# Reordered tails of the last attention block, the time mixing and the last projection of a two-layer decoder kernel

### Which function is being tuned?

```python
x = layernorm(x + L1_attn(x))       # 16 heads of 128: softmax(q k^T / sqrt(128)) v, times wo, plus bo
x = layernorm(x + wkv(x, ctx))      # k = x, v = ctx
x = layernorm(x + L1_ffn(x))

def step(carry, kv_t):              # wkv: one token, w = -exp(time_decay), u = time_first
    aa, bb, pp = carry
    ww = u + kt
    q = maximum(pp, ww)
    e1, e2 = exp(pp - q), exp(ww - q)
    y_t = (e1 * aa + e2 * vt) / (e1 * bb + e2)
    q2 = maximum(pp + w, kt)
    e1b, e2b = exp(pp + w - q2), exp(kt - q2)
    return (e1b * aa + e2b * vt, e1b * bb + e2b, q2), y_t

def L1_ffn(x):
    base_out = x @ W_base.T + b_base
    expert = argmax(x @ router_W.T)             # 1 of 8
    return base_out + 2.0 * (x @ A[expert].T) @ Bw[expert]
```

### What does the change do?

Attention: the value projection of sequence 0 moves in front of the first two query/key projections and starts once that sequence's transposed tokens are there; two of three `keep_clock` matmuls ahead of it go. In the tail of the last two heads ScalarE's and VectorE's high and low parts are put in another order, `output` of head N-3 moves in front of the last weighing of the values, and the last head's output is split so that the four products which need no low part of the head run first. Time mixing: the running maxima are scanned by sequence, the sequence that is normed first ahead; the matmuls of the keys go in front of those that wait for the maxima; the second denominator's product moves from VectorE to GpSimd, which lets both reciprocals follow each other; the residual is added in front of the second denominator's sum, and banks are exchanged for it. Seven of the nine `keep_clock` matmuls in this stage go. Projection: both residuals are added while the tokens are turned (the one `keep_clock` matmul there goes), and `base` of sequence 1 moves in front of the second transposition of the routed part.

```diff
--- before.py
+++ after.py
@@ -101,7 +101,7 @@
     var_eps = m.sb("ln_var_eps", [P, B])
     rstd = m.sb("ln_rstd", [P, B])
     xT_ps = [bank[6], bank[7]]
-    sum_ps = [[bank[i][:, 0:D] for i in pair] for pair in ((3, 2), (4, 5), (6, 7), (6, 7), (0, 1), (4, 5))]
+    sum_ps = [[bank[i][:, 0:D] for i in pair] for pair in ((3, 2), (4, 5), (6, 7), (6, 7), (4, 1), (0, 5))]
     stats_done = m.sem("ln_stats_done")
     moments_done = m.sem("ln_moments_done")
     eps_done = m.sem("ln_eps_done")
@@ -1279,11 +1279,13 @@

     def act_last(act):

-        for k in range(N - 2, N):
-            exponentials(act, k)
-            o_high(act, k)
-        for k in range(N - 3, N):
-            head_high(act, k)
+        exponentials(act, N - 2)
+        o_high(act, N - 2)
+        exponentials(act, N - 1)
+        head_high(act, N - 3)
+        o_high(act, N - 1)
+        head_high(act, N - 2)
+        head_high(act, N - 1)

     def greatest(dve, k):
         dve.wait_ge(scored, k + 1)
@@ -1327,12 +1329,12 @@
         greatest(dve, k + 1)
         invert(dve, k)
         o_multiply(dve, k + 1)
-        o_low(dve, k)
         values_read(dve, k + 1)
         invert(dve, k + 1)
         turned_read(dve, k)
         head_low(dve, k - 1)
         turned_read(dve, k + 1)
+        o_low(dve, k)
         head_low(dve, k)
         o_low(dve, k + 1)
         head_low(dve, k + 1)
@@ -1349,7 +1351,7 @@
                             (lambda: pe.wait_ge(ln["lo_done"], ln["lows"](s + 1))) if k == a == 0 else None)
         last.then_inc(projected, 1)

-    def project_values(pe, i):
+    def project_values(pe, i, wait_low=None):
         if not inside(i):
             return
         c, b = divmod(i, B)
@@ -1358,13 +1360,14 @@
             pe.wait_ge(v_done, i)
         halves(nc, v_ps[:, b * V2:(b + 1) * V2],
                [lambda dt: XTh[:, dt, tokens(b)], lambda dt: XTl[:, dt, tokens(b)]],
-               [lambda dt: wv_hi[:, c % 2, dt, :], lambda dt: wv_lo[:, c % 2, dt, :]], DT).then_inc(v_projected, 1)
+               [lambda dt: wv_hi[:, c % 2, dt, :], lambda dt: wv_lo[:, c % 2, dt, :]], DT, wait_low).then_inc(v_projected, 1)

     def pe_first(pe):
+        pe.wait_ge(ln["hi_done"], s * B + 1)
+        project_values(pe, 0, lambda: pe.wait_ge(ln["lo_done"], ln["lows"](s) + 1))
         pe.wait_ge(ln["hi_done"], (s + 1) * B)
         project(pe, 0)
         project(pe, 1)
-        project_values(pe, 0)
         pe.wait_ge(bo_done, 2)
         for b in range(B):
             ln["residual"](out_ps[b][:, 0:D], b)
@@ -1404,10 +1407,24 @@
             terms = ((head_hi, o_hi), (head_hi, o_lo), (head_lo, o_hi))
             for at, (hd, o) in enumerate(terms):
                 last = nc.tensor.matmul(out_ps[b][:, 0:D], hd[:, k % RING, tokens(b)], o[:, k % RING, :],
-                                        start=False, stop=(k == N - 1 and at == 2))
-
-            if b == B - 1 or k == N - 1:
+                                        start=False, stop=False)
+
+            if b == B - 1:
                 last.then_inc(multiplied, 1)
+
+    def output_last(pe):
+
+        k = N - 1
+        pe.wait_ge(hi_done, k + 1)
+        pe.wait_ge(olo_done, k + 1)
+        for b in range(B):
+            for o in (o_hi, o_lo):
+                nc.tensor.matmul(out_ps[b][:, 0:D], head_hi[:, k % RING, tokens(b)], o[:, k % RING, :],
+                                 start=False, stop=False)
+        pe.wait_ge(lo_done, k + 1)
+        for b in range(B):
+            nc.tensor.matmul(out_ps[b][:, 0:D], head_lo[:, k % RING, tokens(b)], o_hi[:, k % RING, :],
+                             start=False, stop=True).then_inc(multiplied, 1)

     def pe(pe, k):

@@ -1433,10 +1450,10 @@
         turn(pe, k)
         turn(pe, k + 1)
         weigh_values(pe, k)
+        output(pe, k - 1)
         weigh_values(pe, k + 1)
-        output(pe, k - 1)
         output(pe, k)
-        output(pe, k + 1)
+        output_last(pe)

...
@@ -1481,7 +1498,7 @@
     den = place(DT, B, T)
     den_inv = place(DT, B, T)
     y = place(DT, B, T)
-    y_ps = [bank[0], bank[1]]
+    y_ps = [bank[4], bank[1]]
     new_ps, out_ps = [bank[3], bank[5]], [bank[4], bank[0]]
     e_keep = [bank[i][:, 0:B * (T + 1)].rearrange("p (b t) -> p b t", b=B) for i in (1, 2)]
     den_ps, num_ps = [bank[6], bank[7]], [bank[3], bank[5]]
@@ -1599,21 +1616,30 @@
             pool.wait_ge(scanned, 2 * ct + 2)
             tt(num[:, ct, :, :], e_out[:, ct, 0, :, :], aa[:, ct, :, 0:T], ALU.mult).then_inc(num_done[ct], 1)

+        def weigh(ct):
+            pool.wait_ge(exped, exped_at("out_sum", ct))
+            pool.wait_ge(scanned, 2 * ct + 1)
+            tt(den[:, ct, :, :], e_out[:, ct, 0, :, :], bb[:, ct, :, 0:T], ALU.mult).then_inc(den_done[ct], 1)
+
         next_weighted(0)
         next_weighted(1)
-        for ct in range(DT):
-            value_out(ct)
-            sum_out(ct)
+        value_out(0)
+        weigh(1)
+        sum_out(0)
+        value_out(1)
+        sum_out(1)

     def dve(dve):
         tt = nc.vector.tensor_tensor

-        def maximum(ct):
-            nc.vector.tensor_tensor_scan(flat(pp[:, ct, :, :]), flat(w_row[:, ct, :, :]), flat(XTk[:, ct, :, :]), LOW,
+        def maximum(ct, b):
+            if ct == 0:
+                dve.wait_ge(ln["hi_done"], s * B + b + 1)
+            nc.vector.tensor_tensor_scan(pp[:, ct, b, :], w_row[:, ct, b, :], XTk[:, ct, b, :], LOW,
                                          ALU.add, ALU.max).then_inc(pp_done, 1)

         def kept_exponent(ct):
-            dve.wait_ge(pp_done, ct + 1)
+            dve.wait_ge(pp_done, DT + ct + 1)
             tt(d_next[:, ct, :, 1:T + 1], pp[:, ct, :, 0:T], pp[:, ct, :, 1:T + 1], ALU.subtract).then_inc(kept_exponents, 1)

         def scan_bb(ct):
@@ -1641,44 +1667,42 @@
             tt(flat(y[:, ct, :, :]), num_ps[ct][:, 0:BT], flat(den_inv[:, ct, :, :]), ALU.mult).then_inc(y_done[ct], 1)

         dve.wait_ge(starts, STARTS)
-        dve.wait_ge(ln["hi_done"], (s + 1) * B)
-        maximum(0)
-        kept_exponent(0)
-        maximum(1)
-        kept_exponent(1)
+        for ct in range(DT):
+            maximum(ct, 0)
+        for ct in range(DT):
+            maximum(ct, 1)
+            kept_exponent(ct)
         scan_bb(0)
         scan_aa(0)
         weigh(0)
         scan_bb(1)
         scan_aa(1)
-        weigh(1)
         invert(0)
+        invert(1)
         divide(0)
-        invert(1)
         divide(1)

-    def pe_new_exponents(pe, ct):
+    def pe_keys(pe, ct):
+
+        if ct == 0:
+            pe.wait_ge(ln["hi_done"], (s + 1) * B)
+        for ps in (new_ps[ct], out_ps[ct]):
+            nc.tensor.matmul(ps[:, 0:BT].rearrange("p (b t) -> p b t", b=B), ident[:, :], k_of(ct), start=True, stop=False)
+
+    def pe_exponents_of(pe, ct):

         if ct == 0:
             pe.wait_ge(minus_done, 1)
-        pe.wait_ge(pp_done, ct + 1)
-        out = new_ps[ct][:, 0:BT].rearrange("p (b t) -> p b t", b=B)
-        nc.tensor.matmul(out, ident[:, :], k_of(ct), start=True, stop=False)
-        nc.tensor.matmul(out, minus_ident, pp[:, ct, :, 1:T + 1], start=False, stop=True).then_inc(pe_exponents, 1)
-
-    def pe_out_exponents(pe, ct):
-
-        out = out_ps[ct][:, 0:BT].rearrange("p (b t) -> p b t", b=B)
-        nc.tensor.matmul(out, ident[:, :], k_of(ct), start=True, stop=False)
-        nc.tensor.matmul(out, minus_ident, pp[:, ct, :, 0:T], start=False, stop=True).then_inc(pe_exponents, 1)
-
-    def pe_denominator_first(pe, ct):
-        pe.wait_ge(exped, exped_at("out_value", ct))
-        nc.tensor.matmul(den_ps[ct][:, 0:BT], ident[:, :], flat(e_out[:, ct, 1, :, :]), start=True, stop=False)
+        pe.wait_ge(pp_done, DT + ct + 1)
+        for ps, t in ((new_ps[ct], 1), (out_ps[ct], 0)):
+            nc.tensor.matmul(ps[:, 0:BT].rearrange("p (b t) -> p b t", b=B), minus_ident, pp[:, ct, :, t:t + T],
+                             start=False, stop=True).then_inc(pe_exponents, 1)

     def pe_denominator(pe, ct):
         pe.wait_ge(den_done[ct], 1)
-        nc.tensor.matmul(den_ps[ct][:, 0:BT], ident[:, :], flat(den[:, ct, :, :]), start=False, stop=True)\
+        nc.tensor.matmul(den_ps[ct][:, 0:BT], ident[:, :], flat(den[:, ct, :, :]), start=True, stop=False)
+        pe.wait_ge(exped, exped_at("out_value", ct))
+        nc.tensor.matmul(den_ps[ct][:, 0:BT], ident[:, :], flat(e_out[:, ct, 1, :, :]), start=False, stop=True)\
             .then_inc(den_done[ct], 1)

     def pe_numerator(pe, ct):
@@ -1690,6 +1714,7 @@

     def pe_residual(pe):

+        pe.wait_ge(scanned, 2)
         for b in range(B):
             ln["residual"](y_ps[b][:, 0:D], b)

...
@@ -1725,9 +1750,9 @@
     best_rank = m.sb("f1_best_rank", [P, B])
     low = m.sb("f1_low", [P, B, E * R])
     lowT = m.sb("f1_lowT", [P, BT])
-    in_ps = [bank[0], bank[1]]
+    in_ps = [bank[4], bank[1]]
     lowT_ps = [bank[2], bank[3]]
-    sum_ps = [bank[4], bank[5]]
+    sum_ps = [bank[0], bank[5]]
     loaded = m.sem("f1_loaded")
```

(32 more changed lines are left out.)

### Where does the old version spend its time?

How to read it: one execution, slowest core, us unless ns; L and a number is a source line. 1 busy time by engine, 2 the same in 40 slices (tenths; PEclk the granted TensorE clock), 3 DMA queues, 4 the chain that set the end, 5 groups by cost and what they waited for, 6 DMA issues and landing times.

```text
span 205.8 us, 4171 instructions; the slowest of 8 cores (203.6 to 205.8 us)
## 1 busy us (share of the span) xinstructions
PE 191.4 (93%) x1374; PEld 169.8 (83%) x1374; DVE 157.9 (77%) x386; ACT 110.8 (54%) x367; POOL 114.1 (55%) x126
## 2 busy tenths in 40 slices
PE   7699999989979999999998999999999998899991
PEld 7575666567869899999987989999999997786890
DVE  0267999794479576969868699999999877679854
ACT  2019698977441544254424777877886864155020
POOL 3149777746650749449805377677677672216202
PEclk9789999999999999999999999999999999999999
DMA  5880599400888981863900869789953000000001
GB/s 122 264 209 8 149 215 349 159 0 0 254 217 97 329 313 27 224 216 64 362 33 3 237 221 291 237 294 253 325 151 94 0 5 2 0 0 3 0 0 51
DMA packets 18423, 29.74 MB, mean 145 GB/s; under 512 B 2753, under 2 KB 7394, under 8 KB 18402
## 3 DMA queue, kind: packets, MB, share of 16 engines
q1 hardware_dynamic: 18402, 29.47, 48.9%
HBM read 29.18 MB, written 0.29 MB: 143 GB/s over the span
## 4 chain that ended last, share of the span: by engine, by line
PE 77%; DVE 10%; DMA 3%; POOL 3%; issue 3%; ACT 2%; SPq 1%; POOLq 0%; DVEq 0%
PE scores L92 21%; PE bank L350 5%; PE scores L493 5%; PE bank L1406 5%; PE bank L1009 5%; PE scores L81 5%; PE scores L1377 3%; DMA p_w<-in_a_w 3%; PE bank L756 3%; PE bank L1396 3%; PE scores L1908 2%; PE scores L714 2%; PE scores L485 2%; PE scores L1009 2%; PE scores L635 2%
## 5 line engine op out<-in xcount | busy, mean ns | idle before, releaser
L425 ACT ACTIVATE a_probs<-scores,a_negmax 128x128 f32<-128x128 f32 x64 | 22.5, 378 | 4.4 <-DVE a_negmax L432 4.4
L188 POOL TENSOR_TENSOR ln_rstd<-ln_var_eps,minus_half 128x1 f32<-128x1 f32 x12 | 6.6, 552 | 31.4 <-DVE ln_var_eps L136 31.4
L852 POOL TENSOR_TENSOR m_w_lo<-m_w_raw,m_w_hi 128x1024 fp32r<-128x1024 f32 x8 | 19.0, 2377 | 8.8 <-ACT m_w_hi L844 8.3
L1168 POOL TENSOR_TENSOR a_w_lo<-a_w_full,a_w_hi 128x512 fp32r<-128x512 f32 x16 | 21.4, 1336 | 3.7 <-ACT a_w_hi L1158 3.6
L1240 POOL TENSOR_TENSOR a_normed<-a_probs,a_recip 128x256 f32<-128x256 f32 x16 | 11.4, 710 | 17.7 <-DVE a_recip L1301 17.7
L415 POOL TENSOR_TENSOR a_scaled<-a_probs,a_factor 128x1024 f32<-128x1024 f32 x8 | 17.4, 2181 | 6.0 <-DVE a_factor L462 6.0
L1261 ACT ACTIVATE a_probs<-scores,a_negmax 128x128 f32<-128x128 f32 x32 | 11.5, 364 | 13.4 <-DVE a_negmax L1290 13.4
L1143 DVE TENSOR_TENSOR a_w_full<-a_w_raw 128x512 f32<-128x512 f32 x16 | 17.3, 1083 | 0.0
L1908 PE MATMUL scores<-ones 128*128 128x128 f32 x100 | 14.7, 298 | 1.1 <-DVE ones L2058 1.1
L1908 PEld LDWEIGHTS scores<-ones 128*128 128x128 f32 x100 | 13.6, 211 | 1.5 <-DVE ones L2058 1.1
L350 PEld LDWEIGHTS bank<-p_xT,p_w 128*128 128x128 f32 x80 | 11.3, 221 | 4.2 <-DMA p_w<-in_a_w 2.1
(11 more groups left out here) (267 smaller groups left out, 614.8 us busy)
## 6 DMA issues: line engine op xcount, KB each, us to landing
a_w_raw<-in_a_w SPq DMA_DIRECT2D x16, 512.0 KB, 6.0
m_w_raw<-in_m_w SPq DMA_DIRECT2D x8, 512.0 KB, 6.3
a_wv_raw<-in_a_wv SPq DMA_DIRECT2D x8, 512.0 KB, 5.5
a_o_raw<-in_a_wo SPq DMA_DIRECT2D x16, 256.0 KB, 4.8
c_toep<-c_rows_dram SPq DMA_DIRECT2D x1, 2048.0 KB, 13.5
m_w_down<-in_m_down SPq DMA_DIRECT2D x8, 256.0 KB, 5.5
p_w<-in_a_w SPq DMA_DIRECT2D x5, 256.0 KB, 6.2
n_wo<-in_a_wo SPq DMA_DIRECT2D x1, 512.0 KB, 4.6
```

The costliest lines, as they stand in the source:

```text
L425: nc.scalar.activation(probs[:, k % 3, r, :], s_all[k % 2][:, r * T:(r + 1) * T], ACT.Exp, bias=negmax[:, k % 2, r:r + 1], accum_out=sums[ ...
L852: nc.gpsimd.tensor_tensor(w_lo[:, e % RING, :, :], w_raw[:, e % RAW, :, :], w_hi[:, e % RING, :, :].bitcast(F32), ALU.subtract).then_inc(w ...
L1168: nc.gpsimd.tensor_tensor(w_lo[:, h % RING, :, :], w_full[:, h % 2, :, :], w_hi[:, h % RING, :, :].bitcast(F32), ALU.subtract).then_inc(wl ...
```

### How long did it take before?

| what | value |
|---|---|
| median of 3 runs | 206.86 us (206.7 to 207.73) |
| profiled execution, its own time | 207.58 us |
| its span on the slowest core (8 cores: 203.6 to 205.8) | 205.8 us |
| granted TensorE clock of the cores, mean | 0.992 to 1.0 of full speed |
| busy on that core: PE / PEld / DVE / ACT / POOL | 93 / 83 / 77 / 54 / 55 % |
| chain that ended last: PE / DVE / POOL / ACT | 77 / 10 / 3 / 2 % |

### What happened to the run time?

The edit saved 0.89% of the run time.

The changed kernel took 205.05 us against 206.86 us (medians of 11 runs each), a ratio of 0.9911 with a 95% interval of 0.9889 to 0.9934. It is faster by 1.81 us (by the interval, between 1.4 and 2.3); 2.86 had been forecast, and the time lies inside the range, which reaches up to 205.6. Two runs, one of the changed kernel (228.85 us) and one of the first experiment (229.94 us), had a granted clock of 0.82 to 0.90 on four of the eight cores and are left out of the ratios.

What follows compares the result with a forecast made beforehand. The four changed stretches were taken as bound by latency, a chain of waits from engine to engine. Gains of 0.5 + 0.55 + 1.4 + 0.6 = 3.05 us, less a little lost in the attention pipeline, gave 204.0 us, range 203.0 to 205.6.

Steps and rivals of the forecast that it cites:

- Time mixing: Scanning by sequence and moving the second weighting off VectorE start the first reciprocal at 186.65 instead of 188.08: 1.4 us.
- the order of the reciprocals: Time mixing: the two reciprocals of 1.74 us stay in series, so nothing more comes from them.
- the head of the attention: Value projection (0.71 us) fills time while the second sequence is turned; 0.5 us gained, projections pushed back some 0.2.
- a danger of this kind: Attention pipeline: VectorE could absorb the earlier start, losing a little; hence 204.0 us.
- The attention's tail: Low part of output weights (0.61 us) leaves the softmax's front, six of eighteen output matmuls move ahead: together 0.55 us.
- The projection: Last base product (0.71 us) leaves the place before the sum; residual put ahead costs about 0.1: 0.6 us gained.
- The fillers: Ten fewer: TensorE's clock falls to 1.2 GHz in the last stage, doubling about 4 us: 207.9 us; slower 0.05.

Runs made afterwards that it cites:

- the first experiment: Changed kernel with the attention's head as before (query/key projections first, value projection behind, three fillers): 204.91, 204.93 and 205.80 us, ratio 0.9898 to the kernel before.

### Why was the prediction right in direction and too large?

**The main cause of the gain is time mixing**, 1.08 of 1.81 us: VectorE comes to the first reciprocal 1.20 us earlier. Read from the starts on VectorE, behind the statistics of the attention: the first reciprocal starts at 9.07 us in place of 10.27, and from it to the last quotient it is 3.96 us as against 3.94 before. The transposes behind it cost 0.11 more, since both sequences' turns of the first tile now queue in front of those of the second: from the last quotient to the statistics 1.11 us pass in place of 1.00. Two parts were undone alone. With the second denominator's product back on VectorE the stage took 14.50 us in place of 14.14, with the maxima scanned for both sequences at once 14.32, and the kernel before needed 15.22. So the product is worth 0.36 and the split scan 0.18. The other 0.54 was not divided by runs. The trace of the kernel with the product on VectorE shows where most of it lies: reciprocals that follow each other directly, with both quotients behind them, took 3.56 us from the first start to the last quotient, and 3.94 with a quotient in between. The first reciprocal's 1.20 is 0.77 of the product, 0.18 of the scan and about 0.25 that no run took apart, such as the keys placed in front.

**Time mixing had been put at 1.4.** The forecast had the first reciprocal start 1.43 earlier. The two terms it named for that, half of a 0.69 us scan and a product of 0.79, add up to 1.14, near the 1.20 measured; no row stands behind the other 0.3. It said that the order of the reciprocals gives nothing (it gives nearly 0.4). It said that GpSimd would have the second product ready inside the first reciprocal, and it did, 0.98 us before its end; but TensorE's sum behind that product takes 1.13 us and had been left out, and the second reciprocal waits 0.24 for it. With that wait the two reciprocals take 3.76 us from start to end, and 3.36 when the product stays on VectorE; so the order's gain and this loss of 0.40 cancel, which is luck. The transposes' 0.11 had been left out as well.

**The step that failed is the head of the attention.** The forecast took 0.5 us for the value projection that now runs while the second sequence is still being turned. The first row maximum did come 0.53 earlier. But the query/key projections were pushed back by about 0.2, and with them ScalarE's high part and GpSimd's low part of the weights of head 3: from the turned input to GpSimd's start 5.74 us in place of 5.55. VectorE, half a microsecond early, met that subtraction at its beginning instead of near its end, and its product for head 4 waited for it: 1.61 us in place of 0.90. The loop over the heads grew by 0.70, and the head of the attention lost 0.17 in all. Two runs show it. With the head put back as before, its fillers too, the product took 0.90 us and the way from the turned input to the row maximum of head 14 fell from 60.77 to 60.60 us (60.59 in the kernel before). With only ScalarE's high part moved forward, so that GpSimd was done first, the product took 0.68, and that way took 59.87. The forecast had named a danger of this kind (VectorE could absorb the earlier start) and set 0.19 us against its sum for it, without the collision that made it 0.70. All four counts were too large and this one was lost whole; that the time still lies inside the range is owed to the range's upper end, 205.6.

**The attention's tail** gave 0.42, where 0.55 had been counted. The low part of the output weights did leave the softmax's way: the last head's transposition began 3.21 us behind the row maximum of head 14 in place of 3.72, which is 0.51. But from the start of that transposition to the end of sequence 0's last output product, which the statistics take first, it is 3.55 us in place of 3.45. A wait of 0.23 between the weighings of the last two heads' values (0.34 us between two products in place of 0.11) is filled, but TensorE has no gap left there, and sequence 0 is complete with the 17th of the last three heads' 18 products instead of the 15th, at 0.12 us each. This is read from the traces and was not tried by itself.

**The projection** gave 0.48, where 0.6 had been counted. The last base product (0.71 us), which was to leave the chain, didn't leave it; it moved into TensorE's wait for the routing, and TensorE is now on the chain there without a gap. The residual put ahead cost 0.11, as forecast: the router's product starts 3.51 us behind the statistics in place of 3.40. This too is read from the traces alone.

**The fillers** (matmuls whose result nothing reads) were the way in which the time could have ended higher: ten fewer, and a clock that falls in the last stage. In the profiled run of the changed kernel the granted clock of time mixing and projection was 1.00 on all eight cores, and the projection took 7.30 to 7.32 us. It didn't happen there.

### What carries over to other kernels?

An operation that comes earlier meets other company. Before crediting a gain to a pipeline, look at what the freed engine does next and whether GpSimd is in the middle of something that it must wait for; here 0.5 us of lead became 0.17 us of loss, and moving one ScalarE step turned the same lead into a gain of 0.72. Where cores start a stage at different times, intervals between fixed instructions of one core resolve hundredths of a microsecond that whole times cannot.

When a wait is taken from a chain, the next limit can be the queue of the engine that waited: count its work to the end before counting the wait as gained. Here that took 0.1 us each off the attention's tail and the projection, and in time mixing the sum that was left out cost a wait of 0.24.

### What did the runs show of the hardware?

In the attention's loop VectorE's product of two SBUF operands that was issued during GpSimd's subtraction ended 0.54 to 0.56 us after it, whatever the overlap (0.15 to 1.07 us); it took 0.68 us alone. In time mixing the same shows in the second denominator's product (128x256) of the kernel before: it took 0.79 us and ended 0.28 us after the GpSimd product beside it, while the first denominator's took 0.43. So nearly half of the 0.79 that the change took off VectorE was waiting.

Reciprocals of 128x256 values took 1.74 to 1.76 us each with something in between, and 3.36 us for two that followed directly.

In five of the six traces the granted clock of one core fell between 8 and 13 us after its start, in work that neither the change nor the experiments edit, and that core was the slowest of the eight each time, by 0.6 to 1.5 us. So the time of the slowest core holds a part that has nothing to do with the change.

With the second denominator's product back on VectorE, two of eight cores showed the clock fall in the projection. These are the stretch up to ten filler instructions, the one from them to the router's product, and the rest of the projection, on core 1 and then on core 0, which runs the same program (columns: stretch in us, its length, busy time of the engines with counts, granted clock, share and rate of the transfers):

```profile
core 1: us, PE busy (x) PEld busy (x) DVE busy (x) ACT busy (x) POOL busy (x), PEclk, DMA share, GB/s
188.40:191.24 2.84, 2.15 (x13) 1.63 (x13) 2.07 (x7) 0.00 (x0) 0.26 (x1) 1.00 0.00 0
191.24:195.14 3.90, 3.90 (x18) 3.61 (x18) 1.77 (x6) 0.39 (x2) 0.84 (x2) 0.56 0.00 0
195.14:199.02 3.88, 3.88 (x31) 3.49 (x30) 2.13 (x9) 0.94 (x3) 0.00 (x0) 1.00 0.00 0
```

```profile
core 0: us, PE busy (x) PEld busy (x) DVE busy (x) ACT busy (x) POOL busy (x), PEclk, DMA share, GB/s
189.35:192.19 2.84, 2.15 (x13) 1.64 (x13) 2.07 (x7) 0.00 (x0) 0.26 (x1) 1.00 0.00 0
192.19:194.46 2.27, 2.27 (x18) 2.17 (x18) 1.56 (x6) 0.38 (x1) 0.84 (x2) 1.00 0.00 0
194.46:198.34 3.88, 3.88 (x31) 3.50 (x31) 2.35 (x11) 0.94 (x3) 0.00 (x0) 1.00 0.00 0
```

Core 1's clock is 0.56 over the fillers, the transposes and the residual, which is close to the lower of the two levels (1.2 of 2.4 GHz) nearly throughout, and the same 18 matmul instructions take 3.90 us in place of 2.27. It is back at full speed for the rest, so the projection took 8.96 us and not 7.32. Ahead of it the two cores did the same: 2.84 us with 2.15 busy. Such a fall costs about 1.6 us where it strikes, less than the 4 that the forecast had priced it at. That the missing fillers bring it about is not shown: it struck two of forty cores in the five traces with eight or ten fillers fewer, none of eight in the one trace of the kernel before, and no run put the fillers of the last stages back. What decides which core it strikes the runs do not show either.
